# A graph layer: rows of 16 of the 238 edge groups gathered raw during the opening and summed between the others

### What does this kernel compute?

```python
xn = layernorm(x)                                     # x: 12500 x 256
# gnn: H = rows of xn at unit length; edges (src, dst), 212500, sorted by dst, loops included
norm = dinv[src] * dinv[dst]                          # dinv = 1 / sqrt(degree)
z = segment_sum((H @ W_gcn)[src] * norm[:, None], dst) + b_gcn
gnn = l2_normalize_rows(relu(z + beta / n * (H @ (H.T @ H) @ W_V)))
# mix: linear attention, 8 heads of 64
k, v = instance_norm(K), instance_norm(V)             # of xn @ w_qkv.T
mix = (q @ (k.T @ v) / N per head) @ w_out.T + b_out
x = x + gnn + mix
# ffn on layernorm(x): a shared MLP (256-256-128-256) and the best 2 of 4 experts
x = x + shared + gated
```

### What was edited?

The rows of the first 16 groups (112 columns of indices) are gathered straight from x in float32 while the opening runs, in 38 chunks of three indirect DMAs over three landing slots, and each chunk is stored to a stash in HBM. 24 chunks are stored ahead of the first table store, the other 14 after every third table store. The landing slots lie where w1 and w3 were, so those five weight loads move behind the stash.

In the stage of keys and values each run of six tiles takes five gathered groups and one stashed group. The stashed group's raw rows and its source numbers are loaded back. Its factor c[src] is found there: a one-hot of the source number's low seven bits times c in three bf16 parts (21 products), then a comparison with the high bits that picks the column. The factor multiplies the group's one-hot, and 14 float32 products sum the raw rows. The look-ups use the two PSUM banks in which groups are summed.

In the opening ScalarE copies the counts from PSUM in the order in which they are written, VectorE takes six chunks' statistics between the one-hots of the counting, and the test that chooses between the fast and the general path moves behind the degrees. The loads for the middle part are issued behind the stashed groups. Diff, cut to its core:

```diff
+EARLY = 6
 UT = 2
 NU = NT // UT
 SLOTS = 7
 NRC = 3
-NWEIGHTS = 18
+NWEIGHTS = 13
+NLATE = 5
+NS = 16
+NSE = NS * K
+ZA = 16
+BT = 12
+NB = NT // BT
+SCH = 3
+SCHUNKS = [(t, min(SCH, NSE - t)) for t in range(0, NSE, SCH)]
+LANDS = 3
+BEFORE = 24
...
+    stash = nc.dram_tensor("stash", (P, NSE, D), F32, kind="Internal").ap()
+    srow = nc.dram_tensor("srow", (NS, P * K), F32, kind="Internal").ap()
...
+        w13 = sb("w13", [P, LANDS * SCH * D])
+        w1 = w13[:, 0:12 * P].rearrange("p (c m n) -> p c m n", c=2, m=6)
+        w3 = w13[:, 12 * P:12 * P + 3 * D].rearrange("p (r n) -> p r n", r=3)
+        land = w13[:, :].rearrange("p (s k d) -> p s k d", s=LANDS, k=SCH)
...
-                n = g * K + j
+                n = (g + NS) * K + j
...
+        def pool_stash(pool, n):
+
+            t, k = SCHUNKS[n]
+            slot = n % LANDS
+            wait(pool, S[f"so{slot}"], n // LANDS * 16)
+            stand(pool)
+            for j in range(k):
+                pool.indirect_dma_start(land[:, slot, j, :], None, x,
+                                        bass.IndirectOffsetOnAxis(ap=sidx[:, t + j:t + j + 1], axis=0)
+                                        ).then_inc(S[f"sg{slot}"], 16)
+
+        def sp_stash(sp, n):
+            t, k = SCHUNKS[n]
+            slot = n % LANDS
+            sp.wait_ge(S[f"sg{slot}"], n // LANDS * (16 * SCH) + 16 * k)
+            stand(sp)
+            sp.dma_start(stash[:, t:t + k, :], land[:, slot, 0:k, :]).then_inc(S[f"so{slot}"], 16)
+
+        def sp_stash_written(sp):
+            for slot in range(LANDS):
+                sp.wait_ge(S[f"so{slot}"], 16 * len(range(slot, len(SCHUNKS), LANDS)))
+
+        def sp_stash_sources(sp, n):
+            wait(sp, S["s_ohT"], n)
+            stand(sp)
+            sp.dma_start(srcB, srow[ds(n, 1), :].to_broadcast([P, GE])).then_inc(S["s_src"], 16)
+
+        def sp_stash_rows(sp, n):
+            wait(sp, S["s_agg"], n)
+            stand(sp)
+            sp.dma_start(raw, stash[:, ds(n * K, K), :]).then_inc(S["s_raw"], 16)
+
+        def dve_stash_who(dve, n):
+
+            dve.wait_ge(S["s_src"], n * 16 + 16)
+            wait(dve, S["s_oh"], 2 * n)
+            nc.vector.tensor_scalar(ohT, srcB.rearrange("p (n k) -> p k n", k=K), pcol, None,
+                                    ALU.is_equal).then_inc(S["s_ohT"], 1)
+
+        def pe_stash_look(pe, n, bank, ks, added):
+
+            pe.wait_ge(S["s_ohT"], n + 1)
+            if 0 in ks:
+                wait(pe, S["acc"], added)
+            else:
+                pe.wait_ge(S["s_c"], n * K + ks[0])
+            for at_, k in enumerate(ks):
+                for v in range(3):
+                    last = nc.tensor.matmul(pb[bank][:, at_ * NT:at_ * NT + NT], ohT[:, k, :], c3[:, v, :],
+                                            start=(v == 0), stop=(v == 2))
+            last.then_inc(S["s_lk"], 1)
+
+        def dve_stash_scale(dve, n, bank, ks):
+
+            dve.wait_ge(S["s_lk"], 2 * n + (1 if 0 in ks else 2))
+            for at_, k in enumerate(ks):
+                nc.vector.scalar_tensor_tensor(lkj[:, k, :], iota[:, 0:NT], shi[:, ds(n * K + k, 1)],
+                                               pb[bank][:, at_ * NT:at_ * NT + NT], ALU.is_equal, ALU.mult,
+                                               accum_out=csrc[:, k:k + 1]).then_inc(S["s_c"], 1)
+
+        def dve_stash_onehot(dve, n):
+            dve.wait_ge(S["s_c"], n * K + K)
+            nc.vector.tensor_tensor(ohe, dloc[:, ds(n * K, K)].unsqueeze(2).to_broadcast([P, K, W]),
+                                    iota_w[:, :].unsqueeze(1).to_broadcast([P, K, W]),
+                                    ALU.is_equal).then_inc(S["s_oh"], 1)
+            dve.wait_ge(S["s_oh"], 2 * n + 1)
+            nc.vector.tensor_tensor(ohc, ohe, csrc.unsqueeze(2).to_broadcast([P, K, W]),
+                                    ALU.mult).then_inc(S["s_oh"], 1)
+
+        def pe_stash_sum(pe, n, slot, added):
+
+            pe.wait_ge(S["s_raw"], n * 16 + 16)
+            pe.wait_ge(S["s_oh"], 2 * n + 2)
+            pe.wait_ge(S["acc"], added)
+            for k in range(K):
+                for c in range(2):
+                    last = nc.tensor.matmul(AGG[slot][:, c, :], raw[:, k, c * P:c * P + P], ohc[:, k, :],
+                                            start=(k == 0 and c == 0), stop=(k == K - 1 and c == 1),
+                                            skip_group_check=True)
+            last.then_inc(S["s_agg"], 1)
+
+        def dve_stash_add(dve, n, slot, added):
+
+            dve.wait_ge(S["s_agg"], n + 1)
+            dve.wait_ge(S["acc"], added)
+            b, = first_columns(base_i[0:1, ds(n, 1)], mybir.EngineType.DVE, NPAD)
+            win = zT[:, :, ds(b, W)]
+            nc.vector.tensor_tensor(win, win, AGG[slot], ALU.add).then_inc(S["s_acc"], 1)
...
+        LOOK, SUM = ((0, 1, 2, 3, 4), (5, 6)), {5: 0, 11: 1}
+
+        def body_of(r):
+
+            a, at_ = r // 6, r % 6
+            return a, at_, a, 1 - a
+
+        def tiles_in_bodies(engine, step):
+
+            def body(b):
+                for r in range(BT):
+                    g = r - r // 6
+                    gathered = (b * 10 + g, b * 5 + g // 2, g % 2) if r % 6 != 5 else None
+                    step(b * BT + r, b * (BT // 2) + r // 2, r % 2, gathered, b, r)
+
+            body(0)
+            with engine.Fori(1, NB - 2) as b:
+                body(b)
+            body(NB - 2)
+            body(NB - 1)
+            for i in range(NB * BT, NT):
+                g = i - NS
+                step(i, i // 2, i % 2, (g, g // 2, g % 2), NB, i - NB * BT)
...
+            sp.dma_start(sidx[:, NSE:ET], src_t[:, NSE:ET]).then_inc(S["sidx"], 16)
+            sp.dma_start(pcol, c_iota.rearrange("o n -> n o"), allow_slow_non_contiguous=True).then_inc(S["s_pc"], 16)
+            stored = 0
+            while stored < BEFORE:
+                if stored == BEFORE // 2:
+                    sp.wait_ge(S["s_lo"], 6)
+                    sp.dma_start(srow.rearrange("g (p k) -> p g k", k=K),
+                                 slo.rearrange("p (g k) -> p g k", k=K)).then_inc(S["s_row"], 16)
+                sp_stash(sp, stored)
+                stored += 1
             for u in range(NU):
...
+                if u % 3 == 2 and stored < len(SCHUNKS):
+                    sp_stash(sp, stored)
+                    stored += 1
+            assert stored == len(SCHUNKS)
+            sp_stash_written(sp)
+            for to, of in last:
+                sp.dma_start(to, of).then_inc(S["late_w"], 16)
...
+                sp.wait_ge(S["s_row"], 16)
+                sp_stash_sources(sp, 0)
+                sp_stash_rows(sp, 0)
+
+                def tile(i, it, s, gathered, b, r):
+                    load_kv(i, s)
+                    if constant(b, NB):
+                        return
+                    if r == 1 and not constant(b, 0):
+                        sp_stash_rows(sp, b * 2)
+                    if r == 2:
+                        sp_stash_sources(sp, b * 2 + 1)
+                    if r == 7:
+                        sp_stash_rows(sp, b * 2 + 1)
+                    if r == 8 and not constant(b, NB - 1):
+                        sp_stash_sources(sp, b * 2 + 2)
+
+                tiles_in_bodies(sp, tile)
+                sp.wait_ge(S["s_acc"], NS)
+                sp.wait_ge(S["zclear"], NT - ZA + 2)
                 sp_mid(sp)
...
+            pool.wait_ge(S["sidx0"], 16)
+            for n in range(len(SCHUNKS)):
+                pool_stash(pool, n)
...
-                for g in range(NG + 1):
+                for g in range(NG + 1 - NS):
...
-                        X[:, :, g:g + n_].rearrange("p (j k) g -> p g j k", j=WH),
-                        pb[q_ % 2 * NBK + b][:, 0:n_ * HK].rearrange("p (g j k) -> p g j k", j=WH, k=K8)[:, :, :, 0:K],
+                        X[:, :, g:g + n_].rearrange("p (j k) g -> p j k g", j=WH),
+                        pb[q_ % 2 * NBK + b][:, 0:n_ * HK].rearrange("p (g j k) -> p j k g", j=WH, k=K8)[:, :, 0:K, :],
...
             sums(0)
-            sums(1)
-            for c in range(2, 4):
-                counts_out(2 * c - 4)
-                counts_out(2 * c - 3)
-                sums(c)
-            for q_ in range(4, NQ):
+            squares(0)
+            for q_ in range(NQ):
                 counts_out(q_)
+                c = 1 + q_ // 2
+                if c < 4:
+                    (squares if q_ % 2 else sums)(c)
             for c in range(4, NCA):
                 sums(c)
+                squares(c)
...
             for q_ in range(NQ):
                 onehots(q_)
+                if 1 <= q_ <= EARLY:
+                    stats(NCA + q_ - 1)
...
+                    if gathered:
+                        dve_onehot(dve, gathered[0] + 1, 1 - gathered[2])
+                    ahead = not isinstance(i, int) or i + ZA <= NT
+                    if ahead:
+                        clear_sums(i + ZA)
```

(144 more changed lines are left out.)

85 lines of the change are left out of this document (42 added, 43 removed), and 3 rows, old and new, of the table S.

### What did one profiled run look like?

How to read it: one execution, slowest core, us unless ns; L and a number is a source line. 1 busy time by engine, 2 the same in 40 slices (tenths; PEclk the granted TensorE clock), 3 DMA queues, 4 the chain that set the end, 5 groups by cost and what they waited for, 6 DMA issues and landing times.

```text
span 2394.5 us, 52121 instructions
## 1 busy us (share of the span) xinstructions
PE 1916.1 (80%) x16720; PEld 1371.4 (57%) x16720; DVE 1357.5 (57%) x4694; ACT 981.2 (41%) x2520; POOL 1604.0 (67%) x1669
## 2 busy tenths in 40 slices
PE   3107878888878887875898999999999999898877
PEld 3104555555555555554666666666766666666655
DVE  6895444444444444442566666666666666666544
ACT  8893333334333333331343343334434333343323
POOL 0007777777777777777777777777777777777770
PEclk9999999989998999987999999999999999999989
DMA  8186555565555655555566566666566665666650
GB/s 263 39 309 193 171 163 168 163 172 168 164 170 164 170 168 166 170 163 160 168 172 179 172 172 176 174 174 175 170 173 175 175 173 171 170 180 172 173 168 15
DMA packets 181081, 405.87 MB, mean 169 GB/s; under 512 B 34036, under 2 KB 100639, under 8 KB 180879
## 3 DMA queue, kind: packets, MB, share of 16 engines
q0 software_dynamic: 106304, 326.67, 48.6%
q1 hardware_dynamic: 74574, 76.76, 9.9%
HBM read 371.23 MB, written 32.07 MB: 168 GB/s over the span
## 4 chain that ended last, share of the span: by engine, by line
POOL 48%; issue 22%; PE 16%; DVE 6%; ACT 4%; DMA 4%; DVEq 0%; SPq 0%; POOLq 0%; ACTq 0%
POOL G L262 48%; PE bank L658 4%; DMA G<-table,sidx 3%; PE bank L281 3%; PE bank L526 2%; ACT arena L1131 2%; DVE arena L1462 1%; DVE G L1467 1%; PE bank L809 1%; PE bank L777 1%; PE bank L784 1%; PE bank L647 1%; PE bank L519 1%; ACT arena L1118 1%; PE bank L806 1%
## 5 line engine op out<-in xcount | busy, mean ns | idle before, releaser
L262 POOL DMA_INDIRECT G<-table,sidx x1661 | 1603.2, 965 | 727.9 <-issue 708.1
L281 PE MATMUL bank<-oh,G 128*128 128x64 bf16 x9966 | 377.0, 202 | 290.7 <-DMA G<-table,sidx 290.7
L281 PEld LDWEIGHTS bank<-oh,G 128*128 128x128 bf16 x9966 | 351.5, 104 | 345.3 <-DMA G<-table,sidx 273.2
L346 PE MATMUL bank<-wkv,arena 128*128 128x512 f32 x784 | 386.3, 639 | 0.0
L658 PE MATMUL bank<-arena,w 128*128 128x256 f32 x1176 | 288.8, 397 | 0.0
L372 DVE TENSOR_REDUCE arena<-arena 128x16 f32<-128x1024 f32 x98 | 119.6, 1220 | 262.8 <-ACT arena L357 262.8
L658 PEld LDWEIGHTS bank<-arena,w 128*128 128x128 f32 x1176 | 229.5, 199 | 57.7 <-issue 25.0
L346 PEld LDWEIGHTS bank<-wkv,arena 128*128 128x128 f32 x784 | 159.3, 215 | 160.1 <-issue 160.1
L667 ACT ACTIVATE arena<-bank,hb 128x256 f32<-128x256 f32 x294 | 123.0, 469 | 271.0 <-PE bank L658 270.8
L526 PE MATMUL bank<-mp,arena 128*128 128x512 f32 x392 | 186.3, 598 | 0.0
L293 DVE TENSOR_TENSOR zT<-zT,bank 128x128 f32 x238 | 68.4, 287 | 162.0 <-PE bank L281 112.6
(11 more groups left out here) (241 smaller groups left out, 2808.8 us busy)
## 6 DMA issues: line engine op xcount, KB each, us to landing
G<-table,sidx POOLq DMA_INDIRECT x1661
arena<-in_x SPq DMA_DIRECT2D x194, 128.0 KB, 3.4
table<-G SPq DMA_DIRECT2D x49, 384.0 KB, 2.5
out_rows<-arena SPq DMA_DIRECT2D x97, 128.0 KB
zT<-in_x SPq DMA_DIRECT2D x13, 896.0 KB, 11.3
wkv<-in_w_kvT SPq DMA_DIRECT2D x1, 1024.0 KB, 6.4
arena<-in_dst_t SPq DMA_DIRECT2D x1, 830.5 KB, 4.7
sidx<-in_src_t SPq DMA_DIRECT2D x1, 830.5 KB, 6.7
```

Of the source, the lines that this page charges most:

```text
L262: pool.indirect_dma_start(G[:, s * K + j, :], None, table, bass.IndirectOffsetOnAxis(ap=sidx[:, n:n + 1], axis=0)).then_inc(S[f"gat{s}"], 16)
L281: last = nc.tensor.matmul(AGG[s][:, c, :], G[:, s * K + j, o_:o_ + P], oh[:, s, j, :], start=(j == 0 and part == 0 and c == 0), stop=(j == ...
L346: last = nc.tensor.matmul(pb[bank][:, :], ttk[:, s, c, :], wkv[:, c, half * INNER:(half + 1) * INNER], start=(c == 0), stop=(c == 1))
```

### How fast was the old version?

| | before |
|---|---|
| median of 3 runs, us | 2395.38 (2393.96 to 2400.26) |
| the profiled execution, its own time, us | 2396.74 |
| its span in the profile, us | 2394.5 |
| TensorE matmuls busy | 1916.1 us, 80% |
| VectorE busy | 1357.5 us, 57% |
| ScalarE busy | 981.2 us, 41% |
| GpSimd busy | 1604.0 us, 67% |
| DMA traffic | 405.87 MB |
| mean granted TensorE clock | 0.941 |

### What was expected?

The prediction took GpSimd's row gathers to bound the stage of keys and values, with TensorE taking over after the change. It summed 2395 - 89 (that stage) + 43 (opening) = 2349 us and predicted 2347 us, range 2290 to 2390.

### Faster or slower?

Run time stayed within half a per cent, down by 0.26%.

The changed kernel took 2389.69 us (median of 13 runs, 2384.74 to 2396.17) where the kernel before took 2394.92 us (median of 13 runs, 2391.29 to 2400.26): a ratio of 0.9974, 95% interval 0.9962 to 0.9985. It is faster, by 5 us, where 48 were forecast. The profiled execution of the changed kernel has a span of 2383.0 us and is the shortest of its 13, so the account by stages, made from profiled spans, is good to a few microseconds.

What follows compares the result with a forecast made beforehand.

Steps and rivals of the forecast that it cites:

- TensorE's waiting for VectorE in the stage of keys and values: Stage of keys and values: TensorE waits about 2 us on VectorE's factors for each of the 16 stashed groups.
- this stage was bound by gathers: Stage of keys and values before the change: GpSimd's row gathers bind, 9.02 us per group of seven, one group per tile.
- would be bound by TensorE afterwards: Stage of keys and values after the change: TensorE takes over as the bound at 788 us, against 740 us of gathers.
- The stage at 795 us: Stage of keys and values: forecast to take 795 us after the change, a gain of 89 us.
- 2.4 us of net added products: Each stashed group on TensorE: 1.65 us of products swapped for look-ups, about 1.2 us, and float32 products, near 2.8 us.
- own work of 7.3 us a tile: TensorE in the stage of keys and values: its work without gather waits, 7.3 us a tile, 718 us for 98 tiles.
- a wait costs only its own length: Stage of keys and values: waiting entered the sum only as about 2 us within 4.4 us per stashed group.
- The opening 43 us longer: Opening: the last table store lands near 225 us where it was 182, a loss of about 43 us.
- The scaling of rows: Opening: the 24 count copies get shorter, so scaling starts some 20 us earlier.
- The first table store: Opening: goes out at about 130 us, after 21 chunks of three gathers at 1.25 us each.
- the drain behind it: Opening: the table's 19.3 MB and 11 MB of the other 14 chunks share 332 GB/s, 95 us.
- What follows unchanged: After the stage of keys and values: the stage behind keeps its 140 groups, with no change in the sum.

### Why was the prediction wrong?

The direction was right, and so was the exchange of a longer opening for a shorter stage of keys and values; the size was not. The forecast was 2347 us, within 2290 to 2390; the kernel took 2389.69, a gain of 5 us instead of 48. The bulk of the miss is one term of the sum, TensorE's waiting for VectorE in the stage of keys and values: forecast at 2 us for each stashed group, it was 5.0.

1. **That this stage was bound by gathers, and would be bound by TensorE afterwards: the first half right, the second in part.** TensorE's wait for gathers between 300 and 1000 us fell from 131.0 to 0.7 us, and GpSimd came to wait 89.4 us for TensorE. But TensorE was idle for 76 of these 700 us, 70 of them waiting for VectorE, so its own work alone was not the bound.

2. **The stage at 795 us: missed, it took 828.1 (886.4 before).** The forecast charged each stashed group 2.4 us of net added products and about 2 us of waiting. The products were mis-sized a little: 1.38 us of look-ups (1.2 forecast, without a row for it) and 3.24 us of float32 sums (2.8 forecast) in place of 1.61 us for a gathered group, 3.0 us net. The waiting was mis-sized most, and it had no measured duration behind it: 57.6 + 12.5 us of waits for 14 groups between 300 and 1000 us, 5.0 us each. The larger part, 4.1 us, arises because the factors were queued on VectorE behind the tile's own chain, while the next gathered group needed the PSUM bank in which those look-ups lay. With the factors moved ahead of that chain, and no work or traffic changed, the wait vanished, the stage fell to 791.7 us and the kernel to 2353.35 us. That one order on VectorE is therefore the main cause of the small gain: 36 us of the 43 that were missing (40 us if each of the two kernels is taken against the kernel before as measured beside it, 2394.92 and 2398.36). TensorE's added products are not what held the stage at 828 us, for they were all still there at 792. That the stage then took 791.7 us, where 795 was forecast, is partly luck. The forecast's sum holds 756 us of TensorE's work (718 for 98 tiles and 16 x 2.4) and 32 of waiting. The changed kernel had 735.5 and 92.6, the one with the factors ahead 720.6 and 71.1. The own work of 7.3 us a tile was read from the kernel before, at a granted clock of 0.92, and became cheaper as the clock rose to 0.94 and 0.96; that covered part of the waiting.

3. **That a wait costs only its own length: not so, in both directions.** Behind a wait of 2.99 us and one of 4.14 us the granted clock was 0.52 and 0.51, and a group's 42 products took 2.36 us behind the second instead of 1.39. With the factors ahead of the chain the same products kept TensorE busy 14.9 us less over the stage. When the 57.6 us of waits were taken out, though, 40.0 us of waits for gathers came up in the same stretch, so TensorE's idle time fell by 21.5 us only. Together that is 36 us, where 16 waits of 4.1 us alone would have been 66. In that stretch GpSimd still waited 57.9 us for TensorE to free one of the two gather buffers, so each of the two engines waited for the other at times; whether a third buffer would take both away was not tested. The Trainium skill ("TensorE: Matmul & The Clock Gate", section "HAM oscillation — how this bites in real kernels") describes matmuls that start again at the low clock after each wait for operands; the trace agrees, with 0.51 behind the wait of 4.14 us. With the factors ahead of the chain one wait for gathers, of 2.18 us, was followed by 1.00. The Trainium skill ("PSUM — Partial Sum Buffer", section "Engine vs sequencer instructions") says that "ScalarE/VectorE/GpSimdE queues are strict FIFO"; the factors that started at 569.97 us, right after the chain and 4.9 us after their look-ups, are that rule at work.

4. **The opening 43 us longer: it was 46.6, but the pieces differ, and that they cancel is luck.** The three landing slots did fill early and then waited 36.8 us for the input to be issued. The scaling of rows started 14 us earlier (91.0 against 105.0), where 20 were forecast. The first table store was forecast at 130 us and went out at 144.8, since gathers went on at 56.9 instead of 50 and each of the 21 chunks took 4.2 us instead of 3.75; the drain behind it was forecast at 95 us and took 84, at 377 GB/s rather than 332. The reordering of the opening was worth 17.8 us by itself: with it alone, nothing gathered raw, the kernel took 2377.03 us and its first table gather started at 165.0. So the stash's own price in the opening is 64.4 us. With 14 chunks ahead of the table instead of 24, the first table gather came 9.8 us earlier and the kernel took 2376.36 us: about 10 us of the price are order on SyncE's queue, and the rest was not split further; the DMA share of 0.99 to 1.03 while the table is stored points to traffic, which no run shows by taking it away.

5. **What follows unchanged: right.** From the end of the stage to the end of the kernel it was 1325.3 and 1325.5 us.

The account of the profiled spans is -17.8 (order of the opening) + 64.4 (raw gathers and stash in the opening) - 58.3 (stage of keys and values) = -11.7 us, against a measured -11.5. The reordering of the opening alone, at 2377.03 us, is faster than the whole change at 2389.69: as built, the raw gathers lose about 12 us net (16 with each kernel taken against the kernel before as measured beside it), and they gain about 24 (2377.03 to 2353.35) once the factors are made in time.

Not settled: the stall ahead of the look-ups, 11 to 14.7 us in 700. In the kernel with the factors ahead, at 2353.35 us, moving the comparison that makes the look-ups' one-hot behind VectorE's addition left the time at 2353.49 us and made the look-ups wait for the comparison instead.

### What carries over to other kernels?

When work moves from a bound engine to another, give each new handover a price from a row: ask where in the in-order queue of the helping engine the answer will stand, and which buffer or bank the next piece of old work shares with it. Place such an answer ahead of a long chain of its tile, not behind it; here one order was worth 36 us, where the whole change brought 5. And measure the idle resource before filling it: an idle GpSimd in the opening did not mean idle DMA engines, and the raw gathers with their stash, 29 MB more of traffic (14.7 gathered and 14.7 stored), cost 64 us there, some 10 of them by the order of issues. The gathers that GpSimd was spared later are 144 us (16 groups at 9.02 each).

### What did the runs show of the hardware that was not expected?

- A ScalarE copy from PSUM of 385 (in a third of the cases 350) float32 columns to bf16 took 2,207 ns on average with its output scattered and 502 ns with the output written in order and the reads strided. I had expected a shorter copy, but not a factor of four: 42.4 us of ScalarE's opening became 11.1.
- Waits of TensorE of 2.99 and 4.14 us were followed by a granted clock of 0.52 and 0.51, for the next 6.3 and 2.6 us looked at. The length of the wait does not decide it alone: with the factors ahead of the chain, the clock was 0.50 for the 2.4 us behind a wait of 2.21 us, and 1.00 for the 8.1 us behind one of 2.18.
- A raw row of 1,024 bytes is no cheaper to gather for GpSimd than a table row of 1,536: mostly 0.95 us and a gap of 0.30 us for each indirect DMA of 128 rows in both. At these two sizes the price lies with the number of DMAs, not with their bytes.
